# Two-layer perceiver kernel: order of weight loads, tile updates, transpositions and first projections around the context products

## The edit

Of group 0's weight blocks, two are loaded between context matrices, after the matrices 11 and 13, and four behind the last. The updates of the first three tiles stand two batches later on VectorE (at the batches 6, 10 and 14 instead of 4, 8 and 12), and their normalised tiles are written one batch after that. The tiles 0, 1 and 2 are transposed behind the context products 8, 12 and 15, into the banks 6 and 7, and split at once. The first three units of the attention are computed for the columns of three tiles, then for those of the last.

```diff
--- before.py
+++ after.py
@@ -51,6 +51,10 @@
 NCU = 8
 NCQ = 4
 FIRST = 4
+BLOCK_AT = (11, 13)
+UPDATE_AT = (6, 10, 14)
+TURN_AT = (8, 12, 15)
+SPLIT_AT = (12, 15)
 NR = 6
 NA = 10
 EARLY = 6
@@ -371,8 +375,10 @@
                 if b >= NC:
                     sp.wait_ge(s["ctx_scaled"], b - NC + 1)
                 sp.dma_start(cf[b % NC], A["ctx_4096"][b].rearrange("(c p) d -> p c d", p=P)).then_inc(ctx_loaded[b % NC], 16)
-                if B - 2 * NU <= b and (b - B) % 2 == 0:
-                    load_block((b - B + 2 * NU) // 2, 0, True)
+                if b in BLOCK_AT:
+                    load_block(BLOCK_AT.index(b), 0, True)
+            for u in range(len(BLOCK_AT), NU):
+                load_block(u, 0, True)
             for g in range(1, NKV):
                 for u in range(NU):
                     load_block(u, g, False)
@@ -564,6 +570,9 @@
 
 
 
+        def turned_bank(r, t):
+            return (6 if r == 1 else 0) + t % 2
+
         def transpose_tile(pe, r, ready, base, step, t):
             pe.wait_ge(s[ready], base + (t + 1) * step)
             if t >= 2:
@@ -572,7 +581,7 @@
                 else:
                     pe.wait_ge(s["xt_high"], t - 1)
             for c in range(KC):
-                mm = nc.tensor.transpose(bank[t % 2][:, c * P:(c + 1) * P], xn[:, t, c * P:(c + 1) * P], ident[:])
+                mm = nc.tensor.transpose(bank[turned_bank(r, t)][:, c * P:(c + 1) * P], xn[:, t, c * P:(c + 1) * P], ident[:])
             mm.then_inc(s["transposed"], 1)
 
         def transposes(pe, r, ready, base, step=1):
@@ -607,13 +616,18 @@
                     nc.tensor.matmul(pa[S * i:S * i + S, :], xTh[:, c, b * S:(b + 1) * S], cq[b % NCQ][:, c, :], start=(c == 0), stop=(c == CC - 1))
                     mm = nc.tensor.matmul(pb[S * i:S * i + S, :], ones16[:, 0:S], cq[b % NCQ][:, c, :], start=(c == 0), stop=(c == CC - 1))
                 mm.then_inc(s["ctx_used"], 1)
-
-            transposes(pe, 1, "ln_out", TT)
-            pe.wait_ge(s["xt_low"], TT)
+                if b in TURN_AT:
+                    transpose_tile(pe, 1, "ln_out", TT, 1, TURN_AT.index(b))
 
 
             def after(g, n):
                 return not isinstance(g, int) or g >= n
+
+            def early_unit(u, cols):
+                ps = bank[unit_b[u]]
+                for c in range(KC):
+                    mm = split3(ps[:, cols], wh[u][:, c, :], wl[u][:, c, :], xTh[:, c, cols], xTl[:, c, cols], c == 0, c == KC - 1)
+                return mm
 
             def unit(u, g):
                 n = g * NU + u
@@ -669,8 +683,8 @@
                 mm.then_inc(s["pv_done"], 1)
 
 
-            def group(g):
-                for u in range(NU):
+            def group(g, first=0):
+                for u in range(first, NU):
                     if u == 1 and after(g, 2):
                         values(g - 2)
                     if u == 2 and after(g, 1):
@@ -679,7 +693,18 @@
                         turn(g - 1)
                     unit(u, g)
 
-            group(0)
+            three, rest = slice(0, N - P), slice(N - P, N)
+            pe.wait_ge(s["xt_low"], TT - 1)
+            for u in range(3):
+                pe.wait_ge(s["w_low"], u + 1)
+                if u == 2:
+                    transpose_tile(pe, 1, "ln_out", TT, 1, TT - 1)
+                    pe.wait_ge(s["x_ready"], TT - 1)
+                early_unit(u, three)
+            pe.wait_ge(s["xt_low"], TT)
+            for u in range(3):
+                early_unit(u, rest).then_inc(s["unit_done"], 1)
+            group(0, 3)
             group(1)
             for g in range(2, NKV):
                 group(g)
@@ -1083,7 +1108,7 @@
         def split_low_tile(ve, r, t):
             ve.wait_ge(s["xt_high"], TT * r + t + 1)
             tok = slice(t * P, (t + 1) * P)
-            ve.tensor_tensor(xTl[:, :, tok], bview(t % 2, KC, P), xTh[:, :, tok], ALU.subtract).then_inc(s["xt_low"], 1)
+            ve.tensor_tensor(xTl[:, :, tok], bview(turned_bank(r, t), KC, P), xTh[:, :, tok], ALU.subtract).then_inc(s["xt_low"], 1)
 
         def split_low(ve, r):
             for t in range(TT):
@@ -1135,22 +1160,26 @@
                 ve.wait_ge(s["l0x_step"], 2 * t + 2)
                 ve.scalar_tensor_tensor(out=x[:, t, :], in0=acc, scalar=s12[:, 0:1], in1=x[:, t, :], op0=ALU.mult, op1=ALU.add).then_inc(s["x_ready"], 1)
                 norm_stats(ve, 1, t)
-                if t >= 1:
-                    norm_out(ve, 1, t - 1)
 
             for b in range(B):
                 ve.wait_ge(s["ctx_scaled"], b + 1)
                 if b >= NCQ:
                     ve.wait_ge(s["ctx_used"], b - NCQ + 1)
                 ve.tensor_scalar(cq[b % NCQ], cu[b % NCU], MID, 1.0, ALU.subtract, ALU.mult).then_inc(s["ctx_coded"], 1)
-                if b >= B - LEAD:
-                    weight(b - B + LEAD, 0)
-                if b % PB == 0 and b:
-                    tile_update(b // PB - 1)
+                if b - 2 in BLOCK_AT:
+                    weight(BLOCK_AT.index(b - 2), 0)
+                if b in UPDATE_AT:
+                    tile_update(UPDATE_AT.index(b))
+                if b - 1 in UPDATE_AT:
+                    norm_out(ve, 1, UPDATE_AT.index(b - 1))
+                if b in SPLIT_AT:
+                    split_low_tile(ve, 1, SPLIT_AT.index(b))
+            weight(2, 0)
+            split_low_tile(ve, 1, TT - 2)
             tile_update(TT - 1)
             norm_out(ve, 1, TT - 1)
             ve.wait_ge(s["const_loaded"], 80)
-            split_low(ve, 1)
+            split_low_tile(ve, 1, TT - 1)
 
             def tb(v):
                 return v[:].rearrange("p (o s) -> p o s", o=1).to_broadcast([P, B, S])
@@ -1631,10 +1660,13 @@
                 ve.tensor_tensor(x[:, t, :], x[:, t, :], gout[t], ALU.add).then_inc(s["x_ready"], 1)
 
 
+        def split_high_tile(act, r, t):
+            act.wait_ge(s["transposed"], TT * r + t + 1)
+            nc.scalar.activation(xTh[:, :, t * P:(t + 1) * P], bview(turned_bank(r, t), KC, P), ACT.Copy).then_inc(s["xt_high"], 1)
+
         def split_high(act, r):
             for t in range(TT):
-                act.wait_ge(s["transposed"], TT * r + t + 1)
-                nc.scalar.activation(xTh[:, :, t * P:(t + 1) * P], bview(t % 2, KC, P), ACT.Copy).then_inc(s["xt_high"], 1)
+                split_high_tile(act, r, t)
 
         @block.scalar
         def _(act):
@@ -1669,11 +1701,19 @@
                 nc.scalar.activation(cu[b % NCU], cf[b % NC], ACT.Identity, bias=sc[:, 3:4], scale=rc[:, 1:2]).then_inc(s["ctx_scaled"], 1)
                 if b == FIRST - 1:
                     split_high(act, 0)
-                if b >= B - LEAD - 1:
-                    weight_scale(b - B + LEAD + 1, 0)
-            for u in range(LEAD - 1):
-                weight_high(u, 0)
-            split_high(act, 1)
+                if b - 2 in BLOCK_AT:
+                    weight_scale(BLOCK_AT.index(b - 2), 0)
+                if b - 3 in BLOCK_AT:
+                    weight_high(BLOCK_AT.index(b - 3), 0)
+                if b in SPLIT_AT:
+                    split_high_tile(act, 1, SPLIT_AT.index(b))
+            weight_high(1, 0)
+            weight_scale(2, 0)
+            split_high_tile(act, 1, TT - 2)
+            weight_high(2, 0)
+            weight_scale(3, 0)
+            split_high_tile(act, 1, TT - 1)
+            weight_high(3, 0)
 
             def rotate(u, g):
                 act.wait_ge(s["unit_done"], g * NU + u + 1)
@@ -1717,7 +1757,8 @@
                     if u == 5 and after(g, 1):
                         turn_high(g - 1)
                     if u + LEAD - 1 < NU:
-                        weight_high(u + LEAD - 1, g)
+                        if g > 0 or u > 1:
+                            weight_high(u + LEAD - 1, g)
                     elif not last:
                         weight_high(u + LEAD - 1 - NU, g + 1)
                     if u + LEAD + 1 < NU:
@@ -2039,6 +2080,7 @@
 
             for u in range(LEAD - 1):
                 w_low(u, 0)
+            w_low(2, 0)
             ln_root(pool, 1, range(TT - 1, TT))
 
             def rope_sum(u, g):
@@ -2057,7 +2099,8 @@
             def group(g, last):
                 for u in range(NU):
                     if u + LEAD - 1 < NU:
-                        w_low(u + LEAD - 1, g)
+                        if g > 0 or u > 0:
+                            w_low(u + LEAD - 1, g)
                     elif not last:
                         w_low(u + LEAD - 1 - NU, g + 1)
                     if u >= 1:
```

## The program it belongs to

```python
x = x + L0_xattn(layernorm(x), ctx_4096, ...)      # (16, 32, 512) and (16, 512, 512)
x = x + L0_attn(layernorm(x), ...)                 # 32 heads, 8 key/value heads, 4-bit weights
x = x + L0_ffn(layernorm(x), ...)
x = x + L1_xattn(layernorm(x), ctx_4096, mask, ...)
x = x + L1_attn(layernorm(x), ...)
x = x + L1_ffn(layernorm(x), ...)

def L0_xattn(x1, x2):                              # x1: 16 x 32 x 512, x2: ctx
    q = lambda v, s, z: (clip(round(v / s + z), 0, 255) - z) * s
    return q(x1, x1_scale, x1_zp) @ q(x2, x2_scale, x2_zp)

def L0_attn(h):
    deq = lambda qw, sc: (qw - 8.0) * repeat(sc, 128, axis=0)
    q, k, v = (h @ deq(qw, sc) for qw, sc in ...)  # 512 -> 4096, 1024, 1024
    q, k = rope(q), rope(k)
    p = softmax(causal(q @ k.T / sqrt(128)))
    return (p @ v) @ deq(qw_o, scales_o)
```

## Where the time went without the edit

| What | us |
| --- | --- |
| median of 3 runs | 1596.04 |
| lowest, highest | 1592.22, 1598.5 |
| profiled execution, its own time | 1594.01 |
| its span in the trace | 1592.2 |
| TensorE busy | 1498.7 (94% of the span) |
| VectorE busy | 1064.7 (67%) |
| ScalarE busy | 903.6 (57%) |
| GpSimd busy | 474.4 (30%) |

### Its profile

One profiled execution on the slowest core, in us unless ns is written; L12 is line 12 of the kernel. 1 busy time (PEld: TensorE's weight loads), 2 busy tenths in 40 slices (PEclk: granted clock), 3 DMA queues, 4 the chain that ended last, 5 costly groups with the idle time before them and its releaser, 6 DMA issues. The chain is left out here.

```text
span 1592.2 us, 28371 instructions
## 1 busy us (share of the span) xinstructions
PE 1498.7 (94%) x11312; PEld 755.3 (47%) x11312; DVE 1064.7 (67%) x1945; ACT 903.6 (57%) x1646; POOL 474.4 (30%) x360
## 2 busy tenths in 40 slices
PE   3599998987999999999999999999999999998799
PEld 1256664443444445454545454545454444555344
DVE  6679987676756766676677677767776766655423
ACT  5567774334876665656575747565756564533311
POOL 1188881001543332333232223222322221011000
PEclk9899999987999999999999999999999999999799
DMA  9645543842323333434343334333433245401032
GB/s 339 230 133 149 155 135 124 289 126 73 100 87 93 94 74 94 100 93 74 93 100 91 76 89 104 83 80 81 108 82 80 61 100 155 155 2 41 20 101 86
DMA packets 210652, 173.22 MB, mean 109 GB/s; under 512 B 145543, under 2 KB 154152, under 8 KB 208344
## 3 DMA queue, kind: packets, MB, share of 16 engines
q1 hardware_dynamic: 209224, 171.32, 38.9%
q10 hardware_dynamic: 1296, 0.09, 0.1%
HBM read 128.08 MB, written 9.73 MB: 87 GB/s over the span
## 5 line engine op out<-in xcount | busy, mean ns | idle before, releaser
L592 PE MATMUL bank<-area 128*128 128x512 f16 (+2 forms) x1664 | 483.1, 317 | 0.0
L591 PE MATMUL bank<-area 128*128 128x512 f16 (+2 forms) x1664 | 480.7, 318 | 1.5 <-DVE area L1191 0.8
L593 PE MATMUL bank<-area 128*128 128x512 f16 (+2 forms) x1664 | 481.5, 317 | 0.0
L2099 POOL TENSOR_TENSOR area<-area 128x512 f16<-128x512 f32 x128 | 148.6, 1161 | 297.0 <-ACT area L1841 297.0
L591 PEld LDWEIGHTS bank<-area 128*128 128x128 f16 (+1 forms) x1664 | 154.1, 97 | 146.0 <-issue 15.3
L593 PEld LDWEIGHTS bank<-area 128*128 128x128 f16 (+1 forms) x1664 | 154.3, 97 | 120.9
L592 PEld LDWEIGHTS bank<-area 128*128 128x128 f16 (+1 forms) x1664 | 154.4, 97 | 113.3
L1848 ACT ACTIVATE area<-bank 128x512 f16<-128x512 f32 x128 | 76.6, 598 | 221.0 <-PE bank L593 218.6
L1380 DVE SCALAR_TENSOR_TENSOR area<-bank,area 128x512 f16<-128x512 f32 x128 | 88.5, 691 | 152.5 <-ACT area L1842 152.5
L1383 DVE SCALAR_TENSOR_TENSOR area<-bank,area 128x512 f16<-128x512 f32 x128 | 88.1, 689 | 92.2 <-ACT area L1848 92.2
L1840 ACT ACTIVATE area<-bank 128x512 f16<-128x512 f32 x128 | 79.9, 624 | 91.6 <-PE bank L593 91.6
(11 more groups left out here) (228 smaller groups left out, 2775.1 us busy)
## 6 DMA issues: line engine op xcount, KB each, us to landing
area<-in_ctx SPq DMA_DIRECT2D x16, 1024.0 KB, 11.4
xn<-in_ctxT SPq DMA_DIRECT2D x16, 1024.0 KB, 4.8
area<-in_g_q SPq DMA_DIRECT2D x33, 256.0 KB, 2.9
g_pairs<-area SPq DMA_DIRECT2D x33, 256.0 KB, 2.1
Qh<-g_pairs SPq DMA_DIRECT2D x33, 256.0 KB, 2.7
area<-in_qw_q SPq DMA_DIRECT2D x32, 256.0 KB, 2.9
area<-in_scales_q SPq DMA_DIRECT2D x32, 256.0 KB, 4.0
area<-in_qw_o SPq DMA_DIRECT2D x32, 256.0 KB, 3.9
```

The source lines that it names most:

```text
L591: nc.tensor.matmul(ps, lh, rh, start=first, stop=False)
L592: nc.tensor.matmul(ps, lh, rl, start=False, stop=False)
L593: return nc.tensor.matmul(ps, ll, rh, start=False, stop=last)
L2099: pool.tensor_tensor(ksql[:, j, :], ksq[j % 2], ksqh[:, j, :], ALU.subtract).then_inc(s["q_sql"], 1)
```

## A guess before measuring

The prediction took transfers to set the pace in the front, where the change acts. It expected 7.7 us kept at GpSimd's first rope sum to reach the end: 1596.0 - 7.7 = 1588.3, stated as 1588.4 us, range 1583 to 1594.

## Timing with the edit

The kernel needs nearly the same time, 0.21% less.

| | before, us | after, us |
| --- | --- | --- |
| median of 20 runs each | 1594.63 | 1591.61 |
| lowest, highest | 1592.22, 1599.28 | 1589.16, 1594.53 |
| profiled execution, its own time | 1594.01 | 1590.17 |
| its span | 1592.2 | 1588.4 |

The ratio is 0.9979, with a 95% interval of 0.9971 to 0.9986: faster by 0.2%, clear of noise. The forecast was a gain of 7.7 us, so the measured 3.0 us are less than half of it.

A forecast was written before the change was run, and what follows sets the result against it.

The forecast's parts named there:

- Transfers: In the front: four of six weight blocks move behind the last context matrix, which lands near 56.0 us instead of 61.40.
- The update ahead of the last coding: VectorE in the front: the third tile's update, 3.45 us, delays the last coding to near 60.0 us, before 63.52.
- The first units and GpSimd's chain: First attention group: fourth unit starts near 76.5 us instead of 86, GpSimd's first rope sum near 76.9 instead of 84.59.
- TensorE is full behind this group, so the gain should reach the end: Behind the first group: TensorE has no idle time, so the 7.7 us kept there should last to the kernel's end.
- the forecast's way to the other side: Waits before the last context products drop the clock, GpSimd and weight work collides: all given back, 1600 us; slower 0.04.

## Afterwards

### Why the prediction was right about the front and wrong about the end

The change brought 3.0 us (1594.63 to 1591.61), because it gains 8.3 us in the front (profiled pair) and gives back about 5. The forecast was a gain of 7.7 us. The main part of the loss goes to the 36 products that the change adds: they lengthen TensorE's instruction stream, which alone costs 4.7 us by the medians of two kernels with the same work (1587.71 us with the short stream, 1592.41 with the long one). In the traces of the kernels before and after the change 2.6 us of it can be seen, a low clock behind the new place of a stop (1.7) and a longer wait (0.9). A smaller part, 1.7 us in the trace, goes to a low clock right behind the front.

The time itself came out at 1591.61 us, against 1588.4 forecast with a range of 1583 to 1594. That owes something to luck and to the width of the range: the forecast subtracted its gain from 1596.04 us, the median of three runs, and over 20 runs the kernel before took 1594.63. The gain is what the mechanism has to answer for, and less than half of it came.

**Transfers: right.** The forecast was that four weight blocks moved behind the last context matrix let it arrive near 56.0 us instead of 61.4. ScalarE began to scale it at 55.99. The hit is closer than its working: four blocks at about 1.4 us each are 5.6 us, and the sum took 5.4, which is what was measured.

**The update ahead of the last coding: right.** The forecast was that the third tile's update (3.45 us of VectorE) now delays the last coding to about 60.0 us. It began at 59.91, 1.8 us after the matrix was scaled.

**The first units and GpSimd's chain: right, a little low.** The forecast put the fourth unit at 76.5 us and GpSimd's first rope sum at 76.9, so 7.7 us earlier than before. They stood at 75.83 and 76.36, and the sixth unit, which GpSimd releases, at 84.08 instead of 92.42: 8.3 us earlier.

**"TensorE is full behind this group, so the gain should reach the end": wrong.** This step took it for granted that what TensorE gains ahead of a stretch in which it is full is kept behind it. For most of the kernel that holds: from 400 to 1318 us the changed kernel's lead in the traces stays at 6.95 us within 0.02. Two things broke it, one ahead of that stretch and one behind it.

The smaller: TensorE's work now arrives earlier, but VectorE and then GpSimd cannot keep pace in the first group, so TensorE waits in three gaps, 1.36 us for VectorE, 0.60 and 2.14 us for GpSimd. From 95 to 105 us the granted clock was then 0.83, 0.83, 0.66 and 0.83 in the four traces of the changed front (the full kernel, the one ended behind the first attention, and two with 36 of the context products left out), and 1.00 in all three traces of the old front, though TensorE has two gaps there too, of about 0.9 and 1.7 us. At 0.83, ten microseconds lose 1.7, and the lead falls by as much, from 8.3 to 6.7 us. With the gaps filled by idle products the clock was 1.00 in one trace, but the time did not fall measurably (348.30 against 348.36 us, four runs each), so the loss is seen in the traces, while that the gaps cause it rests on one trace. Ended behind the first attention, the kernels before and after the change took 354.00 and 348.36 us: about 5.6 us of the lead were kept there. A clock that drops again was the forecast's way to the other side; it placed it at the last context products and had it take back everything, and it came behind the front and took 1.7 us.

The larger: the forecast did not count the added instructions as a cost, since 36 short products only share the columns of three units in another way. But where TensorE stops without a wait that the profile shows hangs on how many instructions stand ahead of the place. The last attention has four runs of 192 small products. With 11312 products in all a stop of 2.0 us stands in the second run, behind the 170th, and the clock stays full there. With 11348 it stands in the first run, behind the 179th, 2.0 to 2.4 us long, and a clock of 0.57 to 0.79 follows over 8 us. So the stop itself is no loss against before, as both kernels pay one; what is lost in the profiled pair is 1.7 us by the low clock behind its new place, and 0.9 us by a wait for VectorE near 1321 us that is 1.4 to 1.6 us in the three traces with the long stream and 0.4 to 0.6 in the two with the short one.

That the length of the stream does this, and nothing else of the change, was measured on both kernels. With 36 tiny products added at its start, where TensorE idles, the kernel before became 4.8 us slower (1594.00 to 1598.78). With 36 of the context products left out, the changed kernel took 1587.71 us, 6.8 us under the kernel before (1594.55). With 36 tiny ones put back at the start it took 1592.41. So 4.7 us hang on the length of the stream alone, with an uncertainty of about 2 us by the scatter of the nine and ten runs, and without that cost the forecast of 7.7 would have been 0.9 us too high.

How the stop comes about is visible in part. The profile's DMA view, from 1391 to 1395 us of the changed kernel (40 slices of 0.1 us; then the queues):

```profile
GB/s 0 0 0 0 0 0 0 164 0 0 0 0 0 0 0 0 0 0 0 0 0 0 0 0 0 0 0 0 0 0 0 0 0 0 0 0 0 0 0 0
...
q8 instruction: 1, 0.02, 1.5%
```

One packet of an instruction queue starts at 1391.7 us; TensorE stops at 1392.06 and goes on at 1394.07. In the other four traces of full kernels such a packet also starts 0.2 to 0.4 us before the stop. The reading is that the stream is empty while this block is on its way; no run tests it, and other such packets start without a stop (one at 1409.1 us of the changed kernel). The Trainium skill, "Runtime: NRT & Kernel Launch", section "Instruction fetch mechanics", says that instructions are refilled in blocks of 16 KiB while the current ones execute, and that crossing a boundary is mostly hidden. The traces agree on the packets (0.02 MB each) but not on the cost here: a stop of 2.0 us stands in the open.

What stays open: why the clock falls behind the stop in the first run and not behind that in the second, why the wait near 1321 us grows with the stream, and where the rest of the cost lies: the medians give 4.7 us, while the traces show 2.6 us for the changed kernel and 3.1 us between the two kernels with the same work. The two kernels with the short stream even have a further stop, in the fourth run (1.4 us in the kernel before), which the long ones don't have, and are still the faster ones.

### What to carry to other kernels

A gain in the front is not a gain at the end until it is known what the change does to everything that hangs on instruction counts: when a change adds instructions to an engine's stream, test the old kernel with as many idle ones added, because the length that they add, and not their work, may be the price. When work is brought forward on a full engine, ask which partner now falls behind it: here GpSimd set the lead (8.3 us) and left gaps behind which the clock fell. And follow the lead of one and the same product through both traces: here it was steady to 0.02 us for 900 us, which left two short stretches to look at. Ending both kernels behind the front gives the same answer by the clock of the whole run, but four runs each fix it only to a few microseconds.

### What was not expected of the hardware

36 products of 32x32 at a time when TensorE idles for 15 us made the kernel before 4.8 us slower (interval of the ratio 1.0017 to 1.0036). In the trace the loss falls more than a thousand microseconds later: that kernel is still 0.9 us ahead at 1318 us.

The stop is tied to its place in the stream and not to time: it lies at 1427.36 us (its end) and 1422.09 us in the two kernels with the short stream, and at 1394.07, 1395.80 and 1402.08 us in the three with the long one, each time behind the same product of its run (the 170th of the second, the 179th of the first). Nor is it one stop that 36 products push along. Counted from the start, it stands behind product 9972 in the two short streams and behind product 9591 in the three long ones, so 36 more products brought it 381 products earlier: one place became free of a stop, and another got one.
